# Masked attention with a global and a self term: one softmax maximum per block of queries, and a ring of eleven slots

## The edit

One maximum is taken per block (8 groups) instead of one per 4 groups, so the scores of a block stay in the ring until the block's maximum is known. The ring has 11 slots, the low part is written over the exponentials in their slot, and a slot is filled again only after its product. The lags grow to 9 (exponential) and 10 (product). The mask is loaded per group, into buffers of half the size. The output of a block goes from PSUM straight into `total`; the self and global parts are summed in `e_in` and added to it. The row-wise steps move to other positions of the pipeline, and on GpSimd the inverse deviation and the refill come ahead of the low part.

```diff
+RING = 11
-LAG_EXP = 4
-LAG_PV = 6
+LAG_EXP = 9
+LAG_PV = 10
-    ring = sb("ring", [P, GB, GW], FP32)
+    with ExitStack() as early:
+        ring = sb("ring", [P, RING, GW], FP32, early)
+    p_lo = sb("p_lo", [P, RING, GW], F32R)
-    p_lo = sb("p_lo", [P, 2, GW], F32R)
...
             for t in range(STEPS):
-                chunk = t // CG - 1 if t % CG == 0 and 0 < t <= NG else None
+                chunk = t // GB - 1 if t % GB == 0 and 0 < t <= NG else None
...
             # vector
             def low_parts(g):
                 dve.wait_ge(hi_ready, g + 1)
-                if g > 1:
-                    dve.wait_ge(pv_done, g - 1)
-                nc.vector.tensor_tensor(p_lo[:, 1], ring[:, g % GB], p_hi[:, 1], ALU.subtract).then_inc(lo_ready[1], 1)
+                nc.vector.tensor_tensor(p_lo[:, g % RING], ring[:, g % RING], p_hi[:, 1], ALU.subtract).then_inc(lo_ready[1], 1)
...
-            for t in range(STEPS + 6):
-                i = t % CG
+            for t in range(STEPS + 8):
+                i = t % GB
                 if i == 0 and 0 < t <= NG:
-                    find_max(t // CG - 1)
+                    find_max(t // GB - 1)
                 if t < NG:
                     mask_scores(t)
                     if i > 0:
                         running_max(t)
-                    if i == CG - 1:
-                        fold_max(t // CG)
-                if i == 0 and 0 < t <= NG:
-                    shift_scores(t - 4)
-                    shift_scores(t - 3)
-                if i in (1, 2) and CG <= t < NG + CG:
-                    shift_scores(t - 3)
-                if LAG_EXP <= t < NG + LAG_EXP and t % 2 == 1:
+                    if i == GB - 1:
+                        fold_max(t // GB)
+                if LAG_EXP <= t < NG + LAG_EXP and (t - LAG_EXP) % 2 == 1:
                     low_parts(t - LAG_EXP)
-                if (e := first_of(t, GB)) is not None:
+                if GB <= t < NG + GB:
+                    shift_scores(t - GB)
+                if (e := first_of(t, GB + 4)) is not None:
                     row_max(e)
-                if (e := first_of(t, GB + 4)) is not None:
+                if (e := first_of(t, GB + 6)) is not None:
                     base(e)
-                    add_part(2 * e)
-                if (e := first_of(t, GB + 6)) is not None:
-                    add_part(2 * e + 1)
+                if (e := first_of(t, GB + 10)) is not None:
+                    add_part(e)
+                if (e := first_of(t, GB + 11)) is not None:
                     merge(e)
-                if (e := first_of(t, GB + 8)) is not None:
+                if (e := first_of(t, GB + 12)) is not None:
                     moments(e)
-                if (e := first_of(t, GB + 9)) is not None:
+                if (e := first_of(t, GB + 14)) is not None:
                     norm_shift(e)
...
             # gpsimd
             def refill(g):
-                if g + GB < NG:
-                    pool.wait_ge(lo_ready[g % 2], g // 2 + 1)
-                    fill(g % GB)
+                if g + RING < NG:
+                    pool.wait_ge(pv_done, g + 1)
+                    fill(g % RING)
...
-            for t in range(STEPS + 6):
-                if LAG_EXP <= t < NG + LAG_EXP:
-                    if t % 2 == 0:
-                        low_parts(t - LAG_EXP)
-                    refill(t - LAG_EXP)
-                if (e := first_of(t, GB + 9)) is not None:
+            for t in range(STEPS + 8):
+                if (e := first_of(t, GB + 13)) is not None:
                     inverse_std(e)
+                if LAG_PV < t <= NG + LAG_PV:
+                    refill(t - LAG_PV - 1)
+                if LAG_EXP <= t < NG + LAG_EXP and (t - LAG_EXP) % 2 == 0:
+                    low_parts(t - LAG_EXP)
                 if t % GB == 5 and t // GB + 1 < NB:
                     queries_low(t // GB + 1)
```

More of the change, by code:

```diff
@@ L32 @@
 GB = KT // GK
-CG = GB // 2
+RING = 11
 NG = NB * GB
@@ L84, in build @@
         q_in = sb("q_in", [P, 2, 2, DC, QB], F32R)
-        mask_in = sb("mask_in", [P, 2, 2 * GW], U8)
+        mask_in = sb("mask_in", [P, 2, GW], U8)
         q_loaded, q_hi_done, q_split = sem("q_loaded"), sem("q_hi_done"), sem("q_split")
@@ L239, in _ @@
             sp.dma_start(q_raw[:], q_dram[0]).then_inc(q_loaded, 16)
-            sp.dma_start(mask_in[:, 0], mask[0, 0]).then_inc(mask_loaded[0], 16)
-            sp.dma_start(mask_in[:, 1], mask[0, 1]).then_inc(mask_loaded[1], 16)
+            sp.dma_start(mask_in[:, 0], mask[0, 0][:, 0:GW]).then_inc(mask_loaded[0], 16)
+            sp.dma_start(mask_in[:, 1], mask[0, 0][:, GW:2 * GW]).then_inc(mask_loaded[1], 16)
             for i in range(NL - 2, NL):
@@ L520, in attention @@
               q_raw, q_in, mask_in, q_loaded, q_hi_done, q_split, mask_loaded, last_stores):
-    ring = sb("ring", [P, GB, GW], FP32)
+    with ExitStack() as early:
+        ring = sb("ring", [P, RING, GW], FP32, early)
+    p_lo = sb("p_lo", [P, RING, GW], F32R)
     p_hi = sb("p_hi", [P, 2, GW], F32R)
-    p_lo = sb("p_lo", [P, 2, GW], F32R)
     top = sb("top", [P, GW], FP32)
-    part = sb("part", [P, QT, OW], FP32)
     total = sb("total", [P, QT, OW], FP32)
@@ L532, in attention @@
     y_rows = sb("y_rows", [P, QT, D], FP32)
-    tops = sb("tops", [P, 2, QT, 4], FP32)
+    tops = sb("tops", [P, 2, QT, 3], FP32)
     neg_max = sb("neg_max", [P, QT], FP32)
-    part_w = sb("part_w", [P, QT, 4], FP32)
+    part_w = sb("part_w", [P, QT, 3], FP32)
     rden = sb("rden", [P, QT], FP32)
@@ L553, in attention @@
     lo_ready = [sem("lo_even"), sem("lo_odd")]
-    part_taken, part_added, base_made = sem("part_taken"), sem("part_added"), sem("base_made")
-    tops_full, negmax_made, part_w_ready, g_part_made = sem("tops_full"), sem("negmax_made"), sem("part_w_ready"), sem("g_part_made")
+    part_taken, part_added, self_made, base_made = sem("part_taken"), sem("part_added"), sem("self_made"), sem("base_made")
+    tops_full, negmax_made, part_w_ready = sem("tops_full"), sem("negmax_made"), sem("part_w_ready")
     rden_made, merged, y_ready, stat_steps = sem("rden_made"), sem("merged"), sem("y_ready"), sem("stat_steps")
     rstd_steps, shift_ready, normed = sem("rstd_steps"), sem("shift_ready"), sem("normed")
-    TOPS = 5
+    TOPS = GB + 1
     STAT = 2 * QT
@@ L573, in _, with mask_group @@
                 sp.wait_ge(done, count)
[L575 to L579, removed]
+            def mask_group(g):
+                if g < NG:
+                    b, j = divmod(g, GB)
+                    sp.wait_ge(masked, g - 1)
+                    sp.dma_start(mask_in[:, g % 2], mask[b, j // 2][:, GW * (j % 2):GW * (j % 2 + 1)]).then_inc(mask_loaded[g % 2], 16)
             def rows_in(e):
@@ L591, in _ @@
             for b in range(NB + 3):
-                if 0 < b < NB:
-                    mask_piece(b, 1)
+                mask_group(GB * b + 2)
+                if 0 <= b - 3 < NB:
+                    sp.wait_ge(normed, QT * (b - 2))
+                    sp.dma_start(out_rows[b - 3], y_rows[:]).then_inc(y_stored, 16)
                 if b + 1 < NB:
@@ L596, in _ @@
                     sp.dma_start(q_raw[:], q_dram[b + 1]).then_inc(q_loaded, 16)
+                mask_group(GB * b + 3)
+                if 0 <= b - 2 < NB:
+                    x_in(b - 2)
+                mask_group(GB * b + 4)
+                if 0 <= b - 1 < NB:
+                    if b > 1:
+                        sp.wait_ge(part_added, b - 1)
+                    sp.dma_start(e_in[:], e_dram[b - 1]).then_inc(e_loaded, 16)
+                mask_group(GB * b + 5)
                 if 0 <= b - 1 < NB:
                     rows_in(b - 1)
[L599 to L611, removed]
+                for j in range(6, GB + 2):
+                    mask_group(GB * b + j)
             sp.wait_ge(y_stored, 16 * NB)
@@ L639, in spread_max @@
                 if c > 0:
-                    pe.wait_ge(shifted, CG * c)
+                    pe.wait_ge(shifted, GB * c)
                 for t in range(QT):
-                    own = tops[:, c // 2 % 2, t, c % 2:c % 2 + 1].broadcast_to([P, P])
+                    own = tops[:, c % 2, t, 0:1].broadcast_to([P, P])
                     last = nc.tensor.transpose(spread[:, P * t:P * (t + 1)], own, ident[:])
@@ L646, in weigh @@
             def weigh(p, half):
-                c, i = divmod(p, CG)
+                c, i = divmod(p, GB)
                 if half == 0:
@@ L657, in weigh @@
                         first = i == 0 and k == 0
-                        final = i == CG - 1 and k == GK - 1
+                        final = i == GB - 1 and k == GK - 1
                         nc.tensor.matmul(o[:, 0:VW], p_hi[:, p % 2, at], v_hi[:, tile], start=first, stop=False)
                         nc.tensor.matmul(o[:, 0:D], p_hi[:, p % 2, at], v_lo[:, tile], start=False, stop=False)
```

(101 more changed lines are left out.)

## The program it belongs to

```python
x_bar = mean(x, axis=0, keepdims=True)
lQ, lK, lV = masked_x @ Wlq, x @ Wlk, x @ Wlv + blv
gQ, gK, gV = masked_x @ Wgq, x_bar @ Wgk, x_bar @ Wgv + bgv
es, eV = masked_x @ Wes, masked_x @ Wev + bev
local_scores = where(adj, lQ @ lK.T / 16, -1e9)          # 4096 x 4096
global_scores = gQ @ gK.T / 16                           # 4096 x 1
max_score = maximum(max(local_scores, axis=1), maximum(global_scores, es))
le, ge, ee = (exp(s - max_score) for s in (local_scores, global_scores, es))
denom = sum(le, axis=-1) + ge + ee
res = le / denom @ lV + ge / denom * gV + ee / denom * eV
return layernorm(x + maximum(res, masked_x))             # 4096 x 256, eps 1e-5
```

## The kernel as it stood

| | |
|---|---|
| median of 3 runs | 862.3 us (862.26 to 864.82) |
| profiled execution, its own time | 861.94 us |
| span in the profile | 860.2 us |
| TensorE matmul (PE) busy | 836.0 us, 97% |
| VectorE (DVE) busy | 727.0 us, 85% |
| ScalarE (ACT) busy | 372.5 us, 43% |
| GpSimd (POOL) busy | 348.9 us, 41% |
| busiest DMA queue | 20.7% of 16 engines |

### Profiler output for the unedited kernel

The page is one execution under the profiler, slowest core; times in us unless marked ns, Lnnn a source line. Parts: engine busy times, 40 slices in busy tenths (PEclk is TensorE's granted clock), DMA queues, the critical chain, the costliest instruction groups (busy, mean ns, idle before and its releaser), DMA issues. The chain is left out here.

```text
span 860.2 us, 16466 instructions
## 1 busy us (share of the span) xinstructions
PE 836.0 (97%) x6790; PEld 826.1 (96%) x6790; DVE 727.0 (85%) x838; ACT 372.5 (43%) x508; POOL 348.9 (41%) x264
## 2 busy tenths in 40 slices
PE   8999899999999999999999999999999999999975
PEld 7898899999999999999999999999999999999974
DVE  5854697989898898989898989899898989898982
ACT  5533044454543534443545444453534354444443
POOL 5500354444444444334444434444434444443331
PEclk9999999999999999999999999999999999999988
DMA  8277210201121212102021112121110201110201
GB/s 287 87 238 267 98 50 14 86 27 50 52 61 37 75 38 68 44 26 87 25 71 41 50 38 74 38 74 37 52 60 26 87 26 52 60 51 25 63 14 37
DMA packets 40585, 57.92 MB, mean 67 GB/s; under 512 B 3520, under 2 KB 22080, under 8 KB 40512
## 3 DMA queue, kind: packets, MB, share of 16 engines
q1 hardware_dynamic: 40240, 56.64, 20.7%
q10 hardware_dynamic: 272, 0.26, 0.1%
HBM read 44.24 MB, written 12.65 MB: 66 GB/s over the span
## 5 line engine op out<-in xcount | busy, mean ns | idle before, releaser
L627 PE MATMUL s_ps<-q_in,k_hi 128*128 128x256 f32 x2048 | 373.1, 282 | 1.3 <-PEq L109 1.3
L627 PEld LDWEIGHTS s_ps<-q_in,k_hi 128*128 128x128 f32 x2048 | 315.8, 188 | 1.4 <-issue 1.4
L659 PE MATMUL o_ps<-v_hi,p_hi 128*128 128x258 f32 x1024 | 296.2, 289 | 4.2 <-ACT part L848 2.6
L661 PE MATMUL o_ps<-v_hi,p_lo 128*128 128x258 f32 x1024 | 290.0, 283 | 0.0
L660 PE MATMUL o_ps<-v_lo,p_hi 128*128 128x256 f32 x1024 | 289.2, 282 | 0.0
L627 PE MATMUL s_ps<-q_in,k_lo 128*128 128x256 f32 x1024 | 288.4, 282 | 0.0
L885 POOL TENSOR_TENSOR p_lo<-ring,p_hi 128x1024 fp32r<-128x1024 f32 x64 | 169.6, 2651 | 238.4 <-ACT p_hi L825 238.4
L825 ACT ACTIVATE p_hi<-ring 128x1024 fp32r<-128x1024 f32 x128 | 135.9, 1062 | 240.9 <-PE o_ps L661 239.7
L875 POOL MEMSET ring<- 128x1024 f32 x128 | 121.9, 955 | 246.5 <-DVE p_lo L726 186.7
L821 ACT ACTIVATE ring<-ring 128x1024 f32<-128x1024 f32 x128 | 134.9, 1054 | 185.8 <-DVE ring L720 185.3
L659 PEld LDWEIGHTS o_ps<-v_hi,p_hi 128*128 128x128 f32 x1024 | 194.7, 190 | 4.8 <-issue 2.8
(11 more groups left out here) (103 smaller groups left out, 629.3 us busy)
## 6 DMA issues: line engine op xcount, KB each, us to landing
mask_in<-in_mask SPq DMA_DIRECT2D x64, 256.0 KB, 2.8
self_values<-e_out SPq DMA_DIRECT2D x16, 260.0 KB, 3.0
e_in<-self_values SPq DMA_DIRECT2D x16, 260.0 KB, 2.7
stage<-in_xT SPq DMA_DIRECT2D x8, 512.0 KB, 6.8
stage<-in_mxT SPq DMA_DIRECT2D x8, 512.0 KB, 4.5
queries<-q_out SPq DMA_DIRECT2D x16, 256.0 KB, 3.6
q_raw<-queries SPq DMA_DIRECT2D x16, 256.0 KB, 3.0
mx_in<-in_mx SPq DMA_DIRECT2D x16, 256.0 KB, 3.6
```

Source lines behind the costliest of these rows:

```text
L627: last = nc.tensor.matmul(s_ps[:, j % 2, QB * k:QB * (k + 1)], a[:, c, at], q_in[:, b % 2, h, c], start=(n == 0), stop=(n == len(steps) - 1))
L659: nc.tensor.matmul(o[:, 0:VW], p_hi[:, p % 2, at], v_hi[:, tile], start=first, stop=False)
L661: last = nc.tensor.matmul(o[:, 0:VW], p_lo[:, p % 2, at], v_hi[:, tile], start=False, stop=final)
```

## Forecast, written ahead of the run

TensorE was taken as the limit in the attention stage: 862.3 us, less 6.9 for sixteen maxima, plus 4.5 for waits in step 5 and 4 for the tail, gave about 864 us, between 856 and 876.

## Timing with the edit

Change in run time: +5.2%.

The kernel after takes 907.68 us (median of 4; 905.22 to 909.05) against 863.56 for the kernel before: ratio 1.052, 95% interval 1.0499 to 1.0542. The span grew from 860.2 to 907.3 us; the granted clock is 0.99 in both.

A forecast was written before the change was run, and what follows sets the result against it.

The forecast's parts named there:

- sixteen maxima: TensorE, attention stage: sixteen of the 32 maxima removed, 0.43 us each, 6.9 us saved.
- keep TensorE 0.3 us a block waiting for its low part: Step 5 of a block: TensorE waits about 0.3 us for GpSimd's low part, 15 times, 4.5 us added.
- the moments at 4.1 us: Step 5 of a block: VectorE's moments estimated to end 4.1 us into the 5.7 us step.
- the sum: Whole kernel: 862.3 - 6.9 + 4.5 + 4 = about 864 us.
- the upper end of the range: Case where the late refill also delays the mask and next low part, over a microsecond per block; range ends at 876.
- the tightest place: Step 5: GpSimd waits for moments, then root, refill and low part, about 4.5 us; product needs low part at 8.6.
- the longer tail: End of kernel: ten products instead of six run without scores between them, about 4 us more.

## Afterwards

### Why the prediction was wrong

The forecast was 864 us, between 856 and 876; measured were 907.68 against 863.56 before.

The main cause is the ring of eleven slots. (A step is the work on one group of scores; a block of queries has eight, 0 to 7. The mask writes a step's scores into a ring slot that GpSimd has refilled with -1e9; the product with the values is the last to read the slot.) A slot is now freed only by its product, and the product of step t - 1 frees the slot that the mask needs in step t: the refill is made in the step that uses it. Whatever stands ahead of the refill on GpSimd (in step 5 the wait for VectorE's moments and the root, then the low part and the next query's low part ahead of the refill of step 6) stalls the mask 2.04 us in step 5 and 1.02 us in step 6, and VectorE's lateness reaches TensorE as waits of 0.97 and 1.75 us. With a twelfth slot and no operation moved, the stalls and both waits went, and the kernel took 869.04 us. (Room for the slot came from the low parts of the values: two groups of four key tiles share one buffer.)

Point by point:

- The forecast took 6.9 us off for sixteen maxima, 0.43 us each. This fits, and it was eaten. With twelve slots and VectorE making GpSimd's low part of step 7, a block takes 46.80 us against 46.82 before, and in each block TensorE stands 0.20 us for GpSimd's low part of step 5. Such a wait costs more than its idle time: from the last matmul ahead of it to the second behind it takes 0.72 us where two pitches make 0.24. That is 0.48 us a block, about what the maximum had saved.
- The forecast let GpSimd in step 5 wait for the moments, refill late, and so keep TensorE 0.3 us a block waiting for its low part, 4.5 us in all. This is the step that failed. Place and order were right, and with twelve slots that wait is there (0.20 us idle, 0.48 us lost). By the forecast's own numbers there was none: the moments at 4.1 us and about 4.5 us on GpSimd make the 8.6 us at which the product needs the low part. But it priced only the low part behind the refill. The other reader of the refill is the mask; its stall was put at nothing in the sum and left to the upper end of the range as "over a microsecond per block". It was 3.06 us of VectorE a block; with the collision of the next point, a block of TensorE grew by 2.88 us, 37.4 us over 13 steady blocks, where the sum had 4.5 - 6.9 = -2.4.
- What the sum did not have: with the lag of the exponential odd instead of even, GpSimd's low parts fall on the odd steps, and the fold of the maximum stands in step 7. With the low part running beside it the fold took 2.75 us instead of 0.69. With twelve slots, where the low part meets the running maximum ahead of the fold, taking the collision away is worth only 3.2 us; on top of the lateness it is large: with GpSimd's low part of step 7 moved to VectorE alone the kernel with eleven slots took 891.94 us, 15.7 less.
- The forecast called step 5 with root and refill ahead of the low part the tightest place. The order by itself is not the cause. Moved behind refill and low part, the root still left 898.33 us, 9.4 less than without the move, and the same order put into the kernel before left its time alone (861.35 us). With the root moved and step 7's low part on VectorE, 879.87 us were left.
- The forecast gave the longer tail about 4 us more. From the last reduction of the maximum to the end it takes 51.1 us instead of 33.4 (907.3 - 856.22, 860.2 - 826.83). Four more products of 24 matmuls, at 0.12 us each, are 11.5 of the 17.7 and had been done earlier before; about 6 are new. TensorE's waits in this stretch are 6.7 us, all for GpSimd's low part, against 3.4. Most of the rest is the clock: in both tails the granted clock falls for stretches (0.50 from 857 to 859 us, the level of 1.2 GHz, after TensorE had stood 4.58 us for the last turn), and matmuls then start about 0.21 us apart instead of 0.12. That holds for some 30 of them before and 50 after, worth 2.9 and 5.1 us. No run took the tail apart, so its parts are read from the traces alone. With twelve slots it takes 48.5 us; the 3.6 above the four products are most of the 5.5 us by which that run's span is still longer (865.7 against 860.2).

### What to carry to other kernels

When a buffer's release moves to a later point of the pipeline, count in steps how far the refill lies ahead of its use, and list all that stands in front of it on its engine: at zero steps, work on that engine that lasts past the moment of use stalls the next one. Price every reader of a late operation, not only the next one in line. When a lag changes from even to odd, check which operations now meet on engines that block each other.

The Trainium skill, in Perfetto Trace Analysis, section Identifying Performance Opportunities, says that the same gap repeating on the engine that should be full can mean too little buffer space. The two waits a block, 0.97 and 1.75 us, that a twelfth slot removed are such a case.

### What the runs showed of the hardware

VectorE's operations with two SBUF operands and GpSimd's subtraction blocked each other whole, and the blocked time stands in the profile as time of the blocked operation, not as a wait. The fold took 0.69 us alone and 2.75 us when GpSimd's low part was running, ending about 0.6 us after it. The running maximum went from 1.23 to 3.06 us in the same way. GpSimd's low part took 2.40 us when VectorE was the one to wait and 3.35 us when it had to wait for VectorE; with the root moved behind the low part, even its operation on 128x2 elements took 1.05 us instead of 0.19, while VectorE was at its running maximum. VectorE's subtraction of the spread maximum, with one operand in PSUM, stayed at 1.21 us throughout, and the refill, which only writes, at 0.95.

The Trainium skill, in SBUF — State Buffer, section SBUF: two separate sides, states that the port pair of the two engines is an exclusive lock, taken by whichever starts first, and that a VectorE operation with two SBUF inputs meets it only against a GpSimd operation that reads SBUF. The traces agree, with the numbers above.

A short wait cost TensorE more than the idle time shown: 0.48 us for 0.20 shown, 1.23 for 0.97 and 1.96 for 1.75, from the starts of the matmuls around each wait and around the same places without one.
